# Attention value products: query blocks 0 to 3 of a head as one job of four blocks

## What was changed

Heads 0 to 14 have three value jobs instead of four: blocks 0 to 3 as one job of four blocks, blocks 4 and 5, and blocks 6 and 7. The joined job is made at step 4 of its head; the one of blocks 0 and 1 at step 2 is gone. Its home in `pT` is the same memory, seen as 4 key blocks of 512 columns instead of 8 of 256. Key block 0 is multiplied with all four query blocks (512 columns), key block 1 with three (384), key block 2 with two (256), key block 3 with one (128). ScalarE and VectorE evict the 512 columns in one instruction each. The last head keeps its four pairs. Numbers of jobs in waits follow; the waits for the stored q move from step 2 to step 4.

```diff
+        JOINED = 3 * (NH - 1)
+
+        def value_job(n):
+            h, i = divmod(n, NT)
+            if h == NH - 1:
+                return JOINED + i // 2, i // 2 * 2, 2
+            return (3 * h, 0, 4) if i < 4 else (3 * h + i // 2 - 1, i // 2 * 2, 2)
+
+        def values_at(n):
+            h, i = divmod(n, NT)
+            return n > 0 and i in ((0, 4, 6) if h < NH - 1 else (0, 2, 4, 6))
...
         def turned_home(s):
-            return v2[0] if s % 2 and s >= NH * NT // 2 - 4 else pT[s % 2]
+            if s >= JOINED:
+                return v2[0] if s % 2 else pT[0]
+            if s % 3 == 0:
+                return [p.rearrange("p (j b) c -> p j (b c)", b=2) for p in pT[s % 2]]
+            return pT[s % 2]
...
             def values(n):
-                h, i = divmod(n, NT)
-                s = n // 2
+                h = n // NT
+                s, first, count = value_job(n)
                 e.wait_ge(pT_lo, turned_before(n + 1))
-                if i == 1:
+                if first == 0:
                     e.wait_ge(unit_done, unit_no[("V", h // 2, NT // 2 - 1)] + 1)
                 wait_job_bank(e, s)
-                acc = psum[:, job_bank(s), 0:SLAB]
+                acc = psum[:, job_bank(s), 0:count * P]
                 pT_pair = turned_home(s)
                 vh = lambda j: cut(v2[h // 2 % 2], slice(None), j, slice((h % 2) * DH, (h % 2 + 1) * DH))
-                product(e, acc, [(vh(j), cut(pT_pair, slice(None), j, slice(None))) for j in range(i)], last=False)
-                mm = product(e, acc[:, P:SLAB], [(vh(i), cut(pT_pair, slice(None), i, slice(P, SLAB)))], first=False)
+                product(e, acc, [(vh(j), cut(pT_pair, slice(None), j, slice(0, count * P)))
+                                 for j in range(first + 1)], last=False)
+                for d in range(1, count):
+                    mm = product(e, acc[:, d * P:count * P],
+                                 [(vh(first + d), cut(pT_pair, slice(None), first + d, slice(d * P, count * P)))],
+                                 first=False, last=d == count - 1)
                 mm.then_inc(pv_made, 1)
...
             def turned_hi(n):
                 h, i = divmod(n, NT)
-                if n >= 4:
-                    e.wait_ge(pv_made, n // 2 - 1)
+                if value_job(n)[0] >= 2:
+                    e.wait_ge(pv_made, value_job(n)[0] - 1)
...
             for n in range(NH * NT):
-                if n in (0, 2):
+                if n in (0, 4):
                     e.wait_ge(q_half_stored if n == 0 else q_end_stored, 16)
...
-                if n % 2 == 0 and n:
+                if values_at(n):
                     value_hi(n - 1)
...
-        def value_views(s):
-            h, g = divmod(s, NT // 2)
-            dst = [t[:, h % 2, g * SLAB:(g + 1) * SLAB] for t in oT[h // 2 % 2]]
-            return dst, psum[:, job_bank(s), 0:SLAB]
+        def value_views(n):
+            s, first, count = value_job(n)
+            h = n // NT
+            dst = [t[:, h % 2, first * P:(first + count) * P] for t in oT[h // 2 % 2]]
+            return dst, psum[:, job_bank(s), 0:count * P]
```

More of the change, by code:

```diff
@@ L367, in hybrid_block @@
         last_units = {0: ("N", 2), 1: ("O", NP - 1, 3), 4: ("N", 3)}
-        def turned_home(s):
-            return v2[0] if s % 2 and s >= NH * NT // 2 - 4 else pT[s % 2]
+        JOINED = 3 * (NH - 1)
[7 more added lines that the diff above has]
+            return n > 0 and i in ((0, 4, 6) if h < NH - 1 else (0, 2, 4, 6))
+        JOBS = JOINED + NT // 2
+        def turned_home(s):
+            if s >= JOINED:
[3 more added lines that the diff above has]
+            return pT[s % 2]
         def step_units(n):
@@ L403, in hybrid_block @@
             loop_jobs += units_at[n]
-            if n % 2 == 0 and n:
-                loop_jobs.append(n // 2 - 1)
-        loop_jobs.append(NH * NT // 2 - 1)
+            if values_at(n):
+                loop_jobs.append(value_job(n - 1)[0])
+        loop_jobs.append(JOBS - 1)
         loop_jobs += last_units.values()
@@ L469, in load_ffn_weights @@
                 if f == 1 and i == 1:
-                    e.wait_ge(pv_made, NH * NT // 2 - 4)
+                    e.wait_ge(pv_made, JOINED)
                 e.dma_start(f32(wgu[i][:]), wgu_dram[i]).then_inc(ld["wgu"], 16)
@@ L985, in pe_unit @@
                 if a == NP - 1:
-                    e.wait_ge(oT_lo, 8 * a + 4 + b + 1)
+                    e.wait_ge(oT_lo, JOINED + b + 1)
                 elif b == 0:
-                    e.wait_ge(oT_lo, 8 * (a + 1))
+                    e.wait_ge(oT_lo, 6 * (a + 1))
                 for t in range(2):
@@ L1368, in value_hi @@
             def value_hi(n):
-                s = n // 2
+                s = value_job(n)[0]
                 e.wait_ge(pv_made, s + 1)
-                dst, src = value_views(s)
+                dst, src = value_views(n)
                 nc.scalar.activation(dst[0], src, ACT.Identity,
@@ L1399, in turned_views @@
         def turned_views(n, t, a, b):
-            c = (n % 2) * P
-            dst = [p[:, a:b, c:c + P] for p in turned_home(n // 2)]
+            s, first, _ = value_job(n)
+            c = (n % NT - first) * P
+            dst = [p[:, a:b, c:c + P] for p in turned_home(s)]
             src = psum[:, 4 + t % 2, 0:(b - a) * P].rearrange("p (j c) -> p j c", c=P)
             return dst, src
-        def value_views(s):
-            h, g = divmod(s, NT // 2)
-            dst = [t[:, h % 2, g * SLAB:(g + 1) * SLAB] for t in oT[h // 2 % 2]]
-            return dst, psum[:, job_bank(s), 0:SLAB]
+        def value_views(n):
[3 more added lines that the diff above has]
+            return dst, psum[:, job_bank(s), 0:count * P]
         @block.scalar
```

## What the kernel has to compute

```python
b, t, _ = x.shape
h, dh = (N_HEADS, D_HEAD)
scale = 1.0 / np.sqrt(dh).astype(np.float32)
q = (x @ Wq + bq).reshape(b, h, t, dh)
k = (x @ Wk + bk).reshape(b, t, h, dh).transpose(0, 2, 3, 1)
v = (x @ Wv + bv).reshape(b, t, h, dh).transpose(0, 2, 1, 3)
logits = jnp.einsum('bhtd,bhds->bhts', q, k) * scale
mask = jnp.triu(jnp.full((t, t), -jnp.inf, dtype=x.dtype), k=1)
weights = jax.nn.softmax(logits + mask, axis=-1)
out = jnp.einsum('bhts,bhsd->bhtd', weights, v)
out = out.transpose(0, 2, 1, 3).reshape(b, t, h * dh)
return out @ Wo + bo
```

## Baseline

| what | us |
|---|---|
| median of 3 runs (lowest, highest) | 868.16 (867.57, 868.32) |
| the profiled execution, its own time | 871.66 |
| its span | 869.5 |
| TensorE busy in the span | 811.5 (93%) |
| 420 to 560 us: TensorE, VectorE, ScalarE, GpSimd busy, of 140 | 139.57, 95.15, 83.06, 77.62 |
| 560 to 812 us: TensorE, VectorE, ScalarE, GpSimd busy, of 252 | 250.21, 173.43, 147.41, 131.15 |
| mean granted TensorE clock, 420 to 812 us | 1.00 |
| TensorE's waits from 400 to 800 us, all for VectorE's low parts | 3.1 |
| eviction of a value job, 128x256: ScalarE, VectorE | 0.47, 0.48 |
| eviction of a K projection, 128x512: ScalarE, VectorE | 0.68, 0.75 |
| a head near 580 us, block 4: normalisation ends, transposes begin | 580.20, 585.49 |

### Its profile

The page is one execution under the profiler, slowest core; times in us unless marked ns, Lnnn a source line. Parts: engine busy times, 40 slices in busy tenths (PEclk is TensorE's granted clock), DMA queues, the critical chain, the costliest instruction groups (busy, mean ns, idle before and its releaser), DMA issues.

```text
span 869.5 us, 16272 instructions
## 1 busy us (share of the span) xinstructions
PE 811.5 (93%) x6032; PEld 708.5 (81%) x6032; DVE 632.4 (73%) x1107; ACT 516.2 (59%) x986; POOL 460.7 (53%) x516
## 2 busy tenths in 40 slices
PE   5989789889889899997999999999999999999998
PEld 4666677679767778886989999899999999998877
DVE  6985999999887556557666676666776666767754
ACT  6875999999863221135656556556565555655322
POOL 3521999989991603506655465554655545554100
PEclk9999899999999989999999999999999999999999
DMA  7663611211101200771011110111100111203000
GB/s 251 213 205 121 245 51 58 59 46 40 50 26 61 85 0 25 244 276 37 13 37 51 37 42 12 34 50 37 50 23 16 49 38 49 77 3 132 1 25 25
DMA packets 29741, 62.92 MB, mean 72 GB/s; under 512 B 2688, under 2 KB 15776, under 8 KB 29152
## 3 DMA queue, kind: packets, MB, share of 16 engines
q1 hardware_dynamic: 29664, 61.89, 21.3%
HBM read 48.05 MB, written 13.83 MB: 71 GB/s over the span
## 4 chain that ended last, share of the span: by engine, by line
PE 63%; POOL 7%; DVE 6%; issue 3%; ACT 2%; POOLq 0%; DVEq 0%; ACTq 0%
PE psum L316 19%; PE psum L318 17%; PE psum L317 17%; PE psum L1028 7%; POOL weighted L1999 6%; DVE neg_max L1751 1%; PE psum L1015 1%; DVE oT_lo L1771 1%; DVE hid_lo L1710 1%; PE psum L747 1%; ACT oT_hi L1372 1%; PE psum L742 1%; ACT probs L1355 1%; DVE f_tanh L1656 1%; DVE res L1796 0%
## 5 line engine op out<-in xcount | busy, mean ns | idle before, releaser
L1890 POOL TENSOR_SCALAR probs<-probs,row_inv 128x128 f32<-128x128 f32 (+7 forms) x128 | 96.2, 752 | 182.2 <-DVE row_inv L1757 182.0
L1999 POOL TENSOR_TENSOR weighted<-states,rows 128x512 f32<-128x512 f32 x128 | 155.6, 1255 | 7.7 <-DVE states L1597 5.0
L1366 ACT ACTIVATE pT_hi<-psum 128x512 fp32r<-128x512 f32 (+2 forms) x186 | 84.2, 487 | 101.3 <-PE psum L1028 101.2
L1355 ACT ACTIVATE probs<-psum,neg_max 128x128 f32<-128x128 f32 (+7 forms) x128 | 95.1, 743 | 23.7 <-DVE neg_max L1751 19.4
L1765 DVE TENSOR_TENSOR pT_lo<-psum,pT_hi 128x512 fp32r<-128x512 f32 (+2 forms) x186 | 96.9, 549 | 10.3 <-ACT pT_hi L1366 9.2
L1751 DVE TENSOR_REDUCE neg_max<-psum 128x1 f32<-128x128 f32 (+7 forms) x128 | 95.5, 747 | 7.8 <-PE psum L1015 7.3
L742 PE MATMUL psum<-ident,scaledT 128*128 128x128 f32 x496 | 81.1, 288 | 20.4 <-DVE states L1597 12.2
L1225 ACT ACTIVATE decay<-dt,aneg 128x512 f32<-128x512 f32 x124 | 89.1, 719 | 6.3 <-DVE states L1597 6.0
L1028 PE MATMUL psum<-ident,probs 128*128 128x128 f32 x576 | 85.4, 275 | 5.2 <-DVE pT_lo L1765 4.1
L742 PEld LDWEIGHTS psum<-ident,scaledT 128*128 128x128 f32 x496 | 56.5, 146 | 37.9 <-DVE states L1597 24.0
L318 PE MATMUL psum<-pT_hi,v_lo 128*128 128x256 f32 (+1 forms) x308 | 86.1, 280 | 0.0
(11 more groups left out here) (206 smaller groups left out, 2238.4 us busy)
## 6 DMA issues: line engine op xcount, KB each, us to landing
rows<-bc_dram SPq DMA_DIRECT2D x33, 256.0 KB, 3.2
xn<-q_dram SPq DMA_DIRECT2D x16, 512.0 KB, 4.1
idx<-in_indices SPq DMA_DIRECT2D x8, 696.0 KB, 5.5
wq_raw<-in_Wq SPq DMA_DIRECT2D x8, 512.0 KB, 3.9
q_dram<-qstage SPq DMA_DIRECT2D x1, 4096.0 KB, 13.5
q_dram<-qstage SPq DMA_DIRECT2D x1, 3072.0 KB, 13.4
wgu_hi<-wgu_dram SPq DMA_DIRECT2D x2, 1392.0 KB, 6.6
wgu_lo<-wgu_dram SPq DMA_DIRECT2D x2, 1392.0 KB, 8.0
```

Source lines behind the costliest of these rows:

```text
L1355: nc.scalar.activation(dst, src, ACT.Exp, bias=neg_max[:, h, i:i + 1], accum_out=row_sum[:, h, i:i + 1]).then_inc(exp_done, 1)
L1890: nc.gpsimd.tensor_scalar(pr, pr, row_inv[:, h, i:i + 1], 0.0, ALU.mult, ALU.add).then_inc(normed, 1)
L1999: nc.gpsimd.tensor_tensor(weighted[c], state(j), rows[s % 3][:], ALU.mult).then_inc(weighed, 1)
```

## Measured

The edit hardly moved the run time (-0.44%).

| | us |
|---|---|
| before, median of 4 runs (lowest, highest) | 868.24 (867.57, 868.41) |
| after, median of 4 runs (lowest, highest) | 864.2 (862.68, 864.93) |
| ratio (95% interval) | 0.9956 (0.9943 to 0.9969) |

The account below looks back on a forecast made before the run. TensorE's time in the value products was taken to bound the attention loop: 2.07 + 0.05 - 1.94 = 0.18 us saved a head, 2.7 us in 15 heads, giving 865.4 us, range 864.1 to 867.4.

Parts of the forecast that it names:

- TensorE sets the pace: Attention loop: TensorE is busy 250.21 of 252 us, so the gain is its time in the value products.
- The joined job was put at 1.94 us: Value products of blocks 0 to 3: 0.69 + 0.53 + 0.36 + 0.28, plus 0.08 behind transposes, against 2.07 us before.
- A 128-wide three costs far more than half of a 256-wide one: Value products: three 128-wide matmuls take 0.28 us, three 256-wide 0.36; one such three instead of two a head.
- One place less: Score matmul behind a 128-wide three shows 0.45 us instead of 0.40; one such place goes, saving 0.05 a head.
- The sum of 2.7 us: Whole kernel: 0.18 us saved a head on TensorE, in 15 heads 2.7 us.
- a little: ScalarE and VectorE: one eviction of 512 columns instead of two of 256 frees them slightly; no size given.
- The later job delays only work that has slack: Work behind the later joined job: block 4's normalisation ends about 5 us before its transposes, so no delay was expected.
- The way to the other side: Wider eviction after block 4 holds up TensorE every head: 15 x 0.48 costs 7.2 us, 872.7 us; chance of slower 0.06.

## Afterwards

### Why the prediction was right

The kernel became 4.0 us faster (868.24 to 864.2 us; 2.7 to 4.9 by the interval). The main cause is that TensorE, busy for 99% of the time from 420 us to the end of the attention loop, makes the value products of blocks 0 to 3 with 12 matmuls instead of 18 over the same columns. Each product of a key block with query blocks is a group of three matmuls, a three; only one of these threes is now 128 columns wide, where two were. That gives 0.20 us a head in heads 2 to 14. With the joined job kept but its matmuls made in the old shapes, a head gained 0.02 us and the kernel took 867.04 us, 0.9988 of the kernel before timed beside it (0.9972 to 1.0004). The forecast of 865.4 us had this mechanism; it missed part of the gain in the first two heads and misread the slack of the later job.

- TensorE sets the pace, so the change is worth its time in the products: right for heads 2 to 14. In heads 0 and 1 it is not the limit; it waited 6.0 us there before and 5.1 after.
- The joined job was put at 1.94 us against 2.07 for the two jobs: it takes 1.93 to 1.96. The 512- and 384-wide threes behave in the value products as the score rows had shown.
- A 128-wide three costs far more than half of a 256-wide one: right, and more so than its 0.28 us tells. With all 64 of these threes made 256 wide, 11 us more by columns, the kernel took 870.72 us, 3.1 more than the kernel before timed beside it (867.65), and in the loop each place cost 0.037 us more. In the traces the weight loads of the products follow one another at 0.11 us beside 128-wide matmuls and at 0.12 beside 256-wide ones; that the loads hold the narrow matmuls back is read from this and was not tried. The Trainium skill, TensorE: Matmul & The Clock Gate, section LDWEIGHTS (loading the stationary operand), gives the columns of the weights divided by 1.2 in nanoseconds; an estimate by that page for 128 columns is 107 ns. The least distance of these loads, 0.11 us, agrees; the row of a single load reads 0.19 us.
- One place less where the first score matmul behind a 128-wide three shows 0.45 instead of 0.40 us: right, 0.40 now. A head was forecast to gain 0.13 us in the value jobs and 0.05 in the score matmuls, 0.18 together. It gained 0.12 in the value jobs and 0.09 or 0.05, in alternate heads, in the score matmuls: 0.22 or 0.18. What the further 0.04 in every second head comes from was not found.
- The sum of 2.7 us was too small. It took 15 heads at 0.18. The loop gained 3.4 in the traces, because heads 0 and 1, which wait for other engines, gained 0.84 instead of 0.36, and the later heads 0.20. With the old shapes in the joined job heads 0 and 1 gained 0.63, so most of their share is not in the shapes. With the joined job evicted in two instructions instead of one they gained 0.35: about 0.5 us hangs on the single eviction, which the prediction let free the evicting engines "a little", at no price. What the moved job and the order of the banks add was not separated. The 0.6 us between 3.4 and the timed 4.0 is inside the interval; the 29 later executions of the kernel before have a median of 867.65 us, which would make the gain 3.4. The measured 864.2 us lies at the very edge of the stated range, 864.1 to 867.4.
- "The later job delays only work that has slack", with about 5 us between the end of block 4's normalisation and its transposes: this misread a row and looked at the wrong wait. The normalisation that ends at 580.20 us has 512 columns and belongs to block 3; block 4 has 640:

```profile
579.50 0.70 POOL L1890 TENSOR_SCALAR probs<-probs,row_inv 128x512 f32<-128x512 f32 x1 [2.90 <-DVE row_inv L1757]
...
582.58 0.80 POOL L1890 TENSOR_SCALAR probs<-probs,row_inv 128x640 f32<-128x640 f32 x1 [0.82 <-DVE row_inv L1757]
```

It ends at 583.38, 2.1 us ahead of the transposes at 585.49, and in the changed kernel 1.4 us ahead of them. The close wait is another: VectorE's chain of eviction, row maximum of block 7 and low parts of block 5, on which the transposes of block 6 wait. It had about 0.29 us to spare before and has about 0.13 after, in every second head. With the eviction in two instructions, 0.28 us longer over the two engines, these heads lost 0.18 us and the kernel took 865.64 us, 0.9974 of the kernel before (0.9958 to 0.9989). The way to the other side that the prediction named, a late eviction, was there and fell short of acting by about 0.13 us. The prediction had not looked at this wait, so that it did not act was luck.

### What to carry to other kernels

Where every matmul loads weights of its own and TensorE never waits, count 128-wide matmuls almost as if they had 256 columns, and join jobs so that fewer of them are narrow: read the distance between weight loads, not the columns. Before a job is made later and wider, look for the tightest wait that follows its eviction on the evicting engines, and check by the columns of a row which block it belongs to: here 1.4 us were left ahead of the transposes of block 4, and 0.13 ahead of those of block 6.

### What was not expected of the hardware

The same job takes a different time in alternate heads, and the home of its moving operand (one of the two buffers `pT`) is what goes with it. Before, blocks 4 and 5 always used the first home and blocks 6 and 7 the second (2.16 and 2.74 us). With three jobs a head the homes alternate, and in the changed kernel blocks 4 and 5 take 2.12 us from the second home (here 560.24 to 562.36) and 2.16 from the first (586.53 to 588.69):

```profile
560.24 0.37 PE L316 MATMUL psum<-pT_hi,v_hi 128*128 128x256 f32 x1
...
562.36 0.34 PE L316 MATMUL psum<-kT_hi,q_hi 128*128 128x256 f32 x1
```

```profile
586.53 0.36 PE L316 MATMUL psum<-pT_hi,v_hi 128*128 128x256 f32 x1
...
588.69 0.33 PE L316 MATMUL psum<-kT_hi,q_hi 128*128 128x256 f32 x1
```

Blocks 6 and 7 take 2.74 from the second and 2.80 from the first, the joined job 1.93 and 1.96: the first home is the slower one each time, by about 2%. The PSUM bank alternates along with the home, but not in step with the time: the slower jobs of blocks 4 and 5 and of blocks 6 and 7 write bank 7, the slower joined job bank 6. The home is not why the gain alternates between 0.18 and 0.22 us a head, since the value jobs take 6.85 us together in both kinds of heads. What makes the first home slower, the address or what else uses that memory then, was not tried.
